# Weight-tile subtractions in four pieces, batch units of 256, 384, 384, 512, 512, and an unrolled program, in a recommender's wide-and-deep network

**Profiler page.** How to read it: one execution, slowest core, us unless ns; L and a number is a source line. 1 busy time by engine, 2 the same in 40 slices (tenths; PEclk the granted TensorE clock), 3 DMA queues, 4 the chain that set the end, 5 groups by cost and what they waited for, 6 DMA issues and landing times.

```text
span 693.8 us, 8801 instructions
## 1 busy us (share of the span) xinstructions
PE 611.0 (88%) x3200; PEld 525.4 (76%) x3200; DVE 361.9 (52%) x464; ACT 259.6 (37%) x370; POOL 468.7 (68%) x427
## 2 busy tenths in 40 slices
PE   0296899999697994689999999799999999999997
PEld 0296899999696873568888788688888788778885
DVE  6335577777455442156545556355564474382243
ACT  4022455646244221036243533244253432171333
POOL 6777777886777877767777778777777788600000
PEclk9998999999988997879999999999999999999999
DMA  7344465665452532324434243334314353314000
GB/s 238 108 144 115 149 176 179 201 203 162 124 205 56 170 89 60 85 80 110 119 85 146 72 155 116 84 115 144 113 25 146 113 144 112 114 44 139 30 1 0
DMA packets 35115, 81.04 MB, mean 117 GB/s; under 512 B 8923, under 2 KB 9655, under 8 KB 35086
## 3 DMA queue, kind: packets, MB, share of 16 engines
q1 hardware_dynamic: 21764, 66.99, 30.2%
q0 software_dynamic: 13312, 13.66, 8.8%
q10 hardware_dynamic: 10, 0.01, 0.0%
HBM read 80.62 MB, written 0.01 MB: 116 GB/s over the span
## 4 chain that ended last, share of the span: by engine, by line
POOL 66%; issue 19%; PE 11%; DMA 2%; DVE 1%; POOLq 0%; ACT 0%; SPq 0%; DVEq 0%
POOL rows L241 66%; PE bank L529 3%; PE bank L531 3%; PE bank L530 3%; DMA rows<-emb,idx 1%; DMA rows<-emb,idx_now 1%; PE bank L540 0%; PE bank L539 0%; PE bank L545 0%; DMA par<-params 0%; POOLq L100 0%; DVE turned L427 0%; ACT last_x L286 0%; DVE h_f L458 0%; DVE wide L412 0%
## 5 line engine op out<-in xcount | busy, mean ns | idle before, releaser
L241 POOL DMA_INDIRECT rows<-emb,idx x208 | 236.1, 1135 | 65.6 <-issue 63.1
L241 POOL DMA_INDIRECT rows<-emb,idx_now x208 | 230.1, 1106 | 64.6 <-issue 62.5
L529 PE MATMUL bank<-x_h,w_h 128*128 128x512 f32 (+1 forms) x520 | 186.6, 359 | 35.9 <-DVE x_l L432 35.0
L402 DVE TENSOR_TENSOR w_l<-w_in,w_h 128x1024 fp32r<-128x1024 f32 x125 | 150.0, 1222 | 119.8 <-ACT w_h L275 118.8
L530 PE MATMUL bank<-x_l,w_h 128*128 128x512 f32 (+1 forms) x520 | 185.0, 356 | 0.0
L531 PE MATMUL bank<-x_h,w_l 128*128 128x512 f32 (+1 forms) x520 | 184.7, 355 | 0.0
L275 ACT CAST w_h<-w_in 128x1024 fp32r<-128x1024 f32 x125 | 128.0, 1048 | 132.7 <-PE bank L531 132.0
L529 PEld LDWEIGHTS bank<-x_h,w_h 128*128 128x128 f32 x520 | 102.6, 197 | 52.0 <-issue 33.1
L529 PE MATMUL bank<-even_h,w_h 128*128 128x512 f32 (+1 forms) x310 | 109.7, 354 | 5.5 <-DVE w_l L402 5.4
L531 PEld LDWEIGHTS bank<-x_h,w_l 128*128 128x128 f32 x520 | 102.4, 197 | 12.9
L530 PEld LDWEIGHTS bank<-x_l,w_h 128*128 128x128 f32 x520 | 102.6, 197 | 12.5
(11 more groups left out here) (71 smaller groups left out, 515.0 us busy)
## 6 DMA issues: line engine op xcount, KB each, us to landing
w_in<-w0e SPq DMA_DIRECT2D x65, 512.0 KB, 4.6
w_in<-w SPq DMA_DIRECT2D x60, 512.0 KB, 3.9
rows<-emb,idx POOLq DMA_INDIRECT x208, 3.1
rows<-emb,idx_now POOLq DMA_INDIRECT x208, 2.7
h_f<-w SPq DMA_DIRECT2D x1, 512.0 KB, 6.0
h_f<-w0n SPq DMA_DIRECT2D x1, 308.0 KB
num_in<-num_t SPq DMA_DIRECT2D x3, 90.0 KB, 4.6
cat_in<-cat SPq DMA_DIRECT2D x1, 208.0 KB, 2.5
```

The costliest lines, as they stand in the source:

```text
L241: pool.indirect_dma_start(rows[q][:, c, :], None, emb, bass.IndirectOffsetOnAxis(ap=at, axis=0)).then_inc(rows_here[q], 16)
L402: nc.vector.tensor_tensor(w_l[:, s, :], w_in[:, s, :], raw(w_h[:, s, :]), ALU.subtract).then_inc(w_split, 1)
L529: nc.tensor.matmul(dst, wh[:, cols], xh, start=False, stop=False)
```

**Starting point.**

- time, median of 3: 697.6 us (696.54 to 698.01)
- span of the profiled execution: 693.8 us
- busy: TensorE matmuls / weight loads: 611.0 us / 525.4 us
- busy: VectorE / ScalarE / GpSimd: 361.9 us / 259.6 us / 468.7 us
- chain that ended last, by engine: POOL 66%, issue 19%, PE 11%, DMA 2%, DVE 1%

**Task.**

```python
emb = emb_tables[table_ids, cat_features]            # 26 tables of 12500 rows x 64; 2048 samples
emb_flat = transpose(emb, (1, 0, 2)).reshape(2048, 26 * 64)
x = concatenate([numerical_features, emb_flat], axis=1)      # 13 + 1664 columns
linear_out = relu(x @ w_wide + b_wide)
h = x
for w, b in ((w0, b0), (w1, b1), (w2, b2), (w3, b3)):        # 1024, 1024, 512, 256 units
    h = relu(h @ w + b)
return sigmoid(h @ w4 + b4 + linear_out)
```

**Modification.** Each subtraction of a weight tile's lower half becomes four instructions of 256 columns, and that of an input group's lower half two. The units become 256, 384, 384, 512, 512. All loops are unrolled, so that every index and semaphore value is a constant: the copies to `idx_now` and the waits ahead of them go, and the four weight slots are taken in rotation across units. The samples, weights and products are the same.

```diff
-UNITS = [256, 256, 512, 512, 512]
+UNITS = [256, 384, 384, 512, 512]
...
-def each_unit(eng, body):
-
-    for u in range(SHORT):
-        body(u, UNITS[u], UNITS[u + 1])
-    with eng.Fori(SHORT, len(UNITS) - 1) as u:
-        body(u, UNIT, UNIT)
-    body(len(UNITS) - 1, UNITS[-1], 0)
...
+def each_unit(body):
+
+    for u, n in enumerate(UNITS):
+        body(u, n, UNITS[u + 1] if u + 1 < len(UNITS) else 0)
+
+
+def slot(u, kt):
+
+    return (STREAM * u + kt) % WS
...
-                nb, nb6 = n // BLK, n // (2 * BLK)
-                for q in range(Q):
-                    pool.wait_ge(rows_here[q], 16 * (b if q < QF else b6))
-                pool.tensor_copy(idx_now[:, 0:QF * nb].rearrange("p (q c) -> p q c", q=QF),
-                                 idx[:, 0:QF * C0].rearrange("p (q c) -> p q c", q=QF)[:, :, bass.ds(b, nb)])
-                pool.tensor_copy(idx_now[:, QF * nb:QF * nb + nb6],
-                                 idx[:, QF * C0:QF * C0 + C6][:, bass.ds(b6, nb6)]).then_inc(idx_copied, 1)
...
-                s = slot(kt)
+                s = slot(u, kt)
                 dve.wait_ge(w_hi, STREAM * u + kt + 1)
-                nc.vector.tensor_tensor(w_l[:, s, :], w_in[:, s, :], raw(w_h[:, s, :]), ALU.subtract).then_inc(w_split, 1)
+                for part in range(4):
+                    of = slice(part * D0 // 4, (part + 1) * D0 // 4)
+                    last = nc.vector.tensor_tensor(w_l[:, s, of], w_in[:, s, of], raw(w_h[:, s, of]), ALU.subtract)
+                last.then_inc(w_split, 1)
...
-                    nc.vector.tensor_tensor(x_l[:, q % XS, :, 0:n], turned[:, :, 0:n], raw(x_h[:, q % XS, :, 0:n]),
-                                            ALU.subtract).then_inc(x_split, 1)
+                    for b in range(2):
+                        last = nc.vector.tensor_tensor(x_l[:, q % XS, b, 0:n], turned[:, b, 0:n], raw(x_h[:, q % XS, b, 0:n]),
+                                                       ALU.subtract)
+                    last.then_inc(x_split, 1)
```

More of the change, by code:

```diff
@@ L33 @@
 NUM = 13
-UNITS = [256, 256, 512, 512, 512]
+UNITS = [256, 384, 384, 512, 512]
 UNIT = max(UNITS)
-SHORT = 2
 BLK = 32
@@ L60, in before, with after, loads, earlier @@
 def before(u, size):
[L62 to L69, removed]
-def each_unit(eng, body):
-    for u in range(SHORT):
-        body(u, UNITS[u], UNITS[u + 1])
-    with eng.Fori(SHORT, len(UNITS) - 1) as u:
-        body(u, UNIT, UNIT)
-    body(len(UNITS) - 1, UNITS[-1], 0)
[L81 to L95, removed]
+    return sum(UNITS[:u]) // size
+def after(u, size):
+    return sum(UNITS[:u + 1]) // size
+def each_unit(body):
[3 more added lines that the diff above has]
+    return (STREAM * u + kt) % WS
+def loads(u, kt):
+    return (STREAM * u + kt) // WS + 1
+def earlier(u, kt):
+    return divmod(STREAM * u + kt - WS, STREAM)
 def build(nc, num_t, cat, emb, w0e, w0n, w1, w2, w3, params, out):
@@ L112, in build @@
         idx = sb("idx", [P, QF * C0 + C6], I32)
-        idx_now = sb("idx_now", [P, QF * UNIT // BLK + UNIT // (2 * BLK)], I32)
         rows = [sb(f"rows{q}", [P, UNIT // BLK if q < QF else UNIT // (2 * BLK), EMB]) for q in range(Q)]
@@ L147, in build @@
         rows_here = [sem(f"rows_here{q}") for q in range(Q)]
-        const_set, idx_step, idx_ready, idx_copied = sem("const_set"), sem("idx_step"), sem("idx_ready"), sem("idx_copied")
+        const_set, idx_step, idx_ready = sem("const_set"), sem("idx_step"), sem("idx_ready")
         fixed_hi, fixed_lo = sem("fixed_hi"), sem("fixed_lo")
-        rows_free, rows_turned, last_placed = sem("rows_free"), sem("rows_turned"), sem("last_placed")
+        rows_turned, last_placed = sem("rows_turned"), sem("last_placed")
         x_hi, x_split = sem("x_hi"), sem("x_split")
@@ L163, in wait @@
         def wait(eng, s, value):
-            if not (isinstance(value, int) and value <= 0):
+            if value > 0:
                 eng.wait_ge(s, value)
@@ L206, in stream @@
                 for kt in range(STREAM):
[L208 to L211, removed]
+                    s = slot(u, kt)
+                    if STREAM * u + kt >= WS:
+                        sp.wait_ge(w_split, STREAM * u + kt - WS + 1)
+                    to = w_in[:, s, :]
                     if kt < ST1:
@@ L218, in stream @@
                         src = w2.rearrange("(j k p) n -> j p k n", k=2, p=P)[kt - ST2]
-                    sp.dma_start(to, src).then_inc(w_here[slot(kt)], 16)
+                    sp.dma_start(to, src).then_inc(w_here[s], 16)
                     if n_next and kt == ST1:
                         sp.wait_ge(num_split, u + 1)
-                        sp.dma_start(num_in[:, 0:n_next], num_t[:, bass.ds(after(u, n, 1), n_next)]).then_inc(num_here, 16)
-            each_unit(sp, stream)
+                        sp.dma_start(num_in[:, 0:n_next], num_t[:, before(u + 1, 1):before(u + 1, 1) + n_next]).then_inc(num_here, 16)
+            each_unit(stream)
         @block.gpsimd
@@ L230, in _, with gather @@
             pool.memset(raw(num_x[:]), 0.0).then_inc(const_set, 1)
-            def gather(u, n, index, index_last):
+            def gather(u, n, n_next):
+                b, b6 = before(u, BLK), before(u, 2 * BLK)
                 for q in range(Q):
-                    if isinstance(u, int) and u == 0:
+                    if u == 0:
                         pool.wait_ge(idx_ready, min(q, 1) + 1)
@@ L237, in gather @@
                         pool.wait_ge(rows_turned, Q * u + q + 1 - Q)
-                        pool.sem_inc(rows_free, 1)
                     for c in range(n // BLK if q < QF else n // (2 * BLK)):
-                        at = index(q, c) if q < QF else index_last(c)
+                        at = q * C0 + b + c if q < QF else QF * C0 + b6 + c
                         pool.indirect_dma_start(
[L242 to L249, removed]
-                nb, nb6 = n // BLK, n // (2 * BLK)
-                for q in range(Q):
-                    pool.wait_ge(rows_here[q], 16 * (b if q < QF else b6))
-                pool.tensor_copy(idx_now[:, 0:QF * nb].rearrange("p (q c) -> p q c", q=QF),
-                                 idx[:, 0:QF * C0].rearrange("p (q c) -> p q c", q=QF)[:, :, bass.ds(b, nb)])
-                pool.tensor_copy(idx_now[:, QF * nb:QF * nb + nb6],
-                                 idx[:, QF * C0:QF * C0 + C6][:, bass.ds(b6, nb6)]).then_inc(idx_copied, 1)
[L258 to L262, removed]
+                            rows[q][:, c, :], None, emb,
+                            bass.IndirectOffsetOnAxis(ap=idx[:, at:at + 1], axis=0)).then_inc(rows_here[q], 16)
+            each_unit(gather)
         @block.scalar
@@ L266, in split_w @@
             def split_w(u, kt):
-                s = slot(kt)
[L269 to L274, removed]
+                s = slot(u, kt)
+                act.wait_ge(w_here[s], 16 * loads(u, kt))
+                if STREAM * u + kt >= WS:
+                    wait_used(act, *earlier(u, kt))
                 nc.scalar.copy(w_h[:, s, :], w_in[:, s, :]).then_inc(w_hi, 1)
@@ L290, in split_x @@
                     wait_used(act, u, 2 * (q - XS) + 1)
-                elif not (isinstance(u, int) and u == 0):
+                elif u > 0:
                     wait_used(act, u - 1, ST1 - 1)
@@ L363, in unit @@
                 act.wait_ge(probs_done, u + 1)
-                act.dma_start(out[:, bass.ds(before(u, P) * P, n)], prob[:, 0:n]).then_inc(stored, 16)
+                act.dma_start(out[:, before(u, 1):before(u, 1) + n], prob[:, 0:n]).then_inc(stored, 16)
             act.wait_ge(w3_here, 16)
@@ L376, in _ @@
             split_x(0, UNITS[0], 1)
-            each_unit(act, unit)
+            each_unit(unit)
             act.wait_ge(stored, 16 * len(UNITS))
@@ L416, in split_x @@
                 size = BLK if q < QF else 2 * BLK
-                dve.wait_ge(rows_here[q], 16 * after(u, n, size))
+                dve.wait_ge(rows_here[q], 16 * after(u, size))
                 wait(dve, x_split, Q * u + q)
@@ L521, in _, with wait_w @@
             split_x(0, UNITS[0], 1)
-            each_unit(dve, unit)
+            each_unit(unit)
         @block.tensor
         def _(pe):
+            def wait_w(u, kt):
+                pe.wait_ge(w_split, STREAM * u + kt + 1)
             def products(dst, wh, wl, m, xh, xl, stop):
@@ L546, in first_tile, with input_tile @@
                 return last
-            def input_tile(u, n, s, xs, b, tiles=range(M0), stop=False):
+            def input_tile(u, n, kt, tiles=range(M0)):
+                s, xs, b, stop = slot(u, kt), kt // 2 % XS, kt % 2, kt == KT0 - 1
                 for m in tiles:
@@ L564, in begin @@
                 pe.wait_ge(num_split, u + 1)
-                if not (isinstance(u, int) and u == 0):
+                if u > 0:
                     for t in (FIRST[3] - 2, FIRST[3] - 1):
@@ L570, in begin @@
                 pe.wait_ge(x_split, Q * u + 1)
-                pe.wait_ge(w_split, STREAM * u + 1)
```

(34 more changed lines are left out.)

**Effect.** Run time went down by 4.7%.

The changed kernel took 665.3 us (median; 662.8 to 666.5) beside 697.8 us for the kernel before: a ratio of 0.953 (95% interval 0.9505 to 0.9555), 32.5 us faster. The profiled executions spanned 662.9 and 693.8 us.

A forecast was written before the change was run, and what follows sets the result against it. The prediction took GpSimd's gathers to bound the kernel, their chain then falling below TensorE, so it counted TensorE's gain: 694 - 27 - 6 - 7 + 4 = 658 us profiled, 661 us timed, within 645 to 680.

The forecast's parts named there:

- The gathers bound the kernel: GpSimd issues 416 indirect transfers one after the other, about 1.12 us each; the chain of waits lies 85% on them.
- GpSimd then waits for at most a piece: Gathers beside weight subtractions: held for one 256-column piece at most, about 1.0 us each, chain loses 50 us.
- the 0.99 us that the prediction called undisturbed: Time of a gather on GpSimd with no hold, against 1.98 us beside three back-to-back 1024-column subtractions.
- The rival of the prediction: GpSimd gets no turn between back-to-back pieces, gathers stay at 1.12 us, ending near 710 us; slower had chance 0.06.
- TensorE's gain: TensorE: 26.6 us waiting ahead of 512-column input tiles, about 6 us low clock, about 7 us first unit's gathers.
- The units are no term: Units of 384 leave TensorE's columns and instruction count as they were, so nothing was added or taken off.
- a few more: GpSimd's chain: the two drains ahead of the index copies go, a few us beyond the 50 us from gathers.
- 58 us more VectorE work and 4 us of that on the path: VectorE gains 125 x 0.46 = 58 us, mostly in idle time; 4 us charged for the first unit's later layers.

**Why the prediction was right, and which of its steps missed.**

**The gathers bound the kernel, and two-input subtractions hold them: shown.** The main cause of the gain is that the embedding gathers on GpSimd wait for shorter VectorE subtractions. Putting the pieces alone into the kernel before took it from 695.9 to 670.2 us; taking the weight pieces alone out of the changed kernel took it to 676.9 us, and taking all pieces out to 685.6 us. With the weight pieces taken out, the mean gather was 1.09 us; with a transpose, as long as the whole subtraction but with one input, in place of 121 of the 125 whole weight subtractions it was 0.98 us, and the time fell from 676.9 to 645.4 us. That kernel leaves out the lower halves of most weight tiles, so it shows the cause and is not one to use. In the kernel before, all 116 gathers that took over 1.1 us ended 0.80 to 0.83 us behind the end of a VectorE instruction with two inputs in SBUF. The Trainium skill, page "SBUF — State Buffer", section "Who interferes with whom", says that a VectorE instruction with two inputs in SBUF contends with a GpSimd instruction that reads SBUF; its section "Summary: rules for kernel authors" says that the second of the two to issue is blocked until the first finishes. The trace agrees for one instruction: a gather that began during three whole subtractions that ended at 172.85 us ended at 173.68 us, 0.83 us behind them. For runs of short ones it does not always: six gathers, told next, waited beyond the end of the subtraction that they met, and there the measurement decides.

**"GpSimd then waits for at most a piece": missed.** The prediction put a gather at about 1.0 us and the chain's gain at 50 us. The mean fell only to 1.05 us and the sum by 29.7 us. Most gathers that start beside a piece now wait for that one, but six of the 416 waited to the end of a run of back-to-back pieces and took 2.8 to 4.1 us, 14.3 us in sum above the undisturbed 0.945 us (the 0.99 us that the prediction called undisturbed ended 0.82 us behind a subtraction of 256 columns, so it was held a little too). One of the six in the timeline of the changed kernel (start, us, instruction):

```profile
251.27 3.01 POOL L212 DMA_INDIRECT rows<-emb,idx  x1 [0.30 <-issue]
...
250.70 2.75 DVE L355 TENSOR_TENSOR w_l<-w_in,w_h 128x256 fp32r<-128x256 f32 x8
```

The run ends at 253.45 us, the gather at 254.28 us, again 0.83 us behind it. The rival of the prediction, that GpSimd gets no turn between pieces, holds in these six cases; most other gathers beside pieces got through sooner. What decides it was not tried.

**TensorE's gain: the sum came out near, in part by luck.** The prediction took off all 26.6 us of waiting ahead of 512-column input tiles, 6 us of low clock and 7 us in the first unit, and added 4 us for more VectorE work. The first of these terms was too large. As the gathers stayed slower than assumed, they still paced TensorE up to 421.7 us: it waited 7.6 us ahead of 512-column tiles and 10.8 us ahead of 384-column ones, and all its waits for input tiles behind the first one fell from 35.9 to 25.9 us, by 10.0 us only. The first unit's 52 gathers gained 4.2 us instead of 7 (1.074 to 0.994 us each). Two waits that the prediction did not count made up for much of it: the 5.4 us for a weight tile's lower half and the 5.0 us for an evacuated tile (a sum copied out of PSUM), both in the second unit of the kernel before, are gone. They were waits for gathers as well: in VectorE's program a transpose of the next unit's rows stands ahead of that weight tile, and another ahead of that evacuation, and VectorE stood there until a gather had landed (kernel before; two waits of TensorE in us, then VectorE's transposes with the idle time before them):

```profile
PE bank L529 <- DVE w_l L402: 5.4, 1, 5.4
PE bank L539 <- ACT even_h L315: 5.0, 1, 5.0
...
182.70 1.25 DVE L427 STREAM_TRANSPOSE turned<-rows 128x1024 f32<-128x1024 f32 x1 [7.40 <-DMA rows<-emb,idx_now]
...
208.64 1.25 DVE L427 STREAM_TRANSPOSE turned<-rows 128x1024 f32<-128x1024 f32 x1 [7.14 <-DMA rows<-emb,idx_now]
```

TensorE's busy time fell by 9.0 us with less time at the low clock: the mean granted clock of the profiled executions rose from 0.965 to 0.981. The sum forecast 658 us profiled, and 662.9 us was measured.

**The units are no term: right.** With the old units 256, 256, 512, 512, 512 the changed kernel took 664.6 us, beside 665.3 us, with ratios of 0.9567 and 0.953 to the kernel before. The new units only move TensorE's waits from 512-column to 384-column tiles.

**The drains, "a few more": right.** The two waits for all rows ahead of the index copies cost about 4 us each in the trace of the kernel before; with the pieces and the old units, the unrolled program brought about 5.6 us (670.2 to 664.6 us).

**58 us more VectorE work and 4 us of that on the path: too large.** A piece shows 0.418 us of its own, but back to back pieces start every 0.34 us (eight in 2.75 us). The group grew from 150.0 to 175.6 us and VectorE in all from 361.9 to 389.5 us, by 27.6 us. TensorE's wait for a weight tile's lower half did not grow but went (5.4 us before, none in the changed kernel).

**The halved input subtractions, which the prediction left out,** depend on the rest: undone alone the kernel took 661.3 us (no loss), but undone beside whole weight subtractions 685.6 instead of 676.9 us.

**What to carry to other kernels.**

When GpSimd issues a long row of indirect transfers and a few of them take twice the time of the others, lay VectorE's timeline beside them: if the long ones end a fixed time behind an instruction with two inputs in SBUF (0.82 us here), the cost is a hold, and shorter instructions, or better ones with a single SBUF input, give it back on GpSimd. Before pricing that gain, find where the next engine takes over: here the gathers ended 37 us earlier and the kernel only 31 us (by the spans), because TensorE needs 145 us for a unit of 512 whatever the gathers do. Look at runs of back-to-back short instructions too, since some holds last through all of the run.

**What the runs showed of the hardware that was not expected.**

- Between back-to-back VectorE instructions of the same kind GpSimd does not always get its turn: six gathers were held to the end of a run of 256-column subtractions, up to 4.05 us, while most gathers that started in such a run passed behind the piece that they met.
- The price of a long two-input instruction depends on how gathers and subtractions fall together: whole input subtractions of 1024 columns cost 16.1 us of gather time in the kernel before (18 of them) and 4.2 us in the kernel with the weight pieces (12).
- A second input need not lie in SBUF, it seems. The gather of 4.05 us began 0.13 us into an addition with one input in PSUM and one in SBUF (`logit`), and 0.48 us ahead of the pieces behind it (timeline of the changed kernel below: start, us, instruction). Of the 62 gathers of the changed kernel that began at least 0.1 us ahead of an instruction with two inputs in SBUF, with none running, 60 passed in 0.95 us; the other two, of 4.05 and 3.68 us, began in such an addition. No run was made to test this.

```profile
517.92 0.68 DVE L458 TENSOR_TENSOR logit<-bank,relu_w 1x512 f32<-1x512 f32 x1 [2.50 <-PE bank L491]
518.05 4.05 POOL L212 DMA_INDIRECT rows<-emb,idx  x1 [0.30 <-issue]
518.53 2.75 DVE L355 TENSOR_TENSOR w_l<-w_in,w_h 128x256 fp32r<-128x256 f32 x8
```

- Four subtractions of 256 columns need about 1.4 us of VectorE where one of 1024 columns needs 1.2 us, less than the 0.42 us that each shows suggests, since each starts before the one ahead has ended.
